# Fetching 13 of a pass's 782 chunks row by row from SyncE in a graph network kernel

**Trace summary.** One profiled execution on the slowest core, in us unless ns is written; L12 is line 12 of the kernel. 1 busy time (PEld: TensorE's weight loads), 2 busy tenths in 40 slices (PEclk: granted clock), 3 DMA queues, 4 the chain that ended last, 5 costly groups with the idle time before them and its releaser, 6 DMA issues.

```text
span 4086.2 us, 37708 instructions
## 1 busy us (share of the span) xinstructions
PE 3077.6 (75%) x12631; PEld 2327.2 (57%) x12631; DVE 864.0 (21%) x1213; ACT 428.3 (10%) x1119; POOL 2967.4 (73%) x3144
## 2 busy tenths in 40 slices
PE   1767777677667677767779899889986778777877
PEld 1555555555455555555556666666664566666665
DVE  5121112111111111111112222222221222222221
ACT  3000000000000000000001111111111111111111
POOL 3777777777677777777767777777756777777775
PEclk6787888888788888888879999999997888888888
DMA  8333333333333333333334444444433333333332
GB/s 211 112 112 112 112 112 112 111 113 112 92 111 113 112 112 111 112 113 111 111 102 125 124 125 127 124 125 125 127 94 95 112 112 111 112 111 113 112 112 86
DMA packets 215515, 469.36 MB, mean 115 GB/s; under 512 B 59817, under 2 KB 114722, under 8 KB 215334
## 3 DMA queue, kind: packets, MB, share of 16 engines
q0 software_dynamic: 150144, 410.19, 35.0%
q1 hardware_dynamic: 62754, 55.51, 4.7%
q10 hardware_dynamic: 2436, 1.20, 0.1%
HBM read 428.28 MB, written 38.40 MB: 114 GB/s over the span
## 4 chain that ended last, share of the span: by engine, by line
POOL 71%; issue 23%; PE 3%; DMA 1%; ACT 1%; DVE 1%; ACTq 0%; POOLq 0%; SPq 0%; DVEq 0%
POOL ring L571 71%; PE ps L970 2%; DMA ring<-h_dram,idx 1%; ACT Hs L625 0%; PE pB L319 0%; DMA onehot<-in_dst_dram 0%; PE pD L343 0%; DVE lns L715 0%; DMA h_dram<-Hs 0%; PE pC L334 0%; DMA ring<-msg_dram,idx 0%; PE pA L312 0%; PE pD L344 0%; PE pB L320 0%; ACTq L597 0%
## 5 line engine op out<-in xcount | busy, mean ns | idle before, releaser
L970 PE MATMUL ps<-ring,onehot 128*125 x7200 | 2116.5, 443 | 943.8 <-DMA ring<-h_dram,idx 660.6
L571 POOL DMA_INDIRECT ring<-h_dram,idx x2346 | 2222.6, 947 | 808.5 <-issue 771.3
L970 PEld LDWEIGHTS ps<-ring,onehot 128*125 128x125 f32 x7200 | 1483.2, 218 | 1403.4 <-issue 1175.2
L571 POOL DMA_INDIRECT ring<-msg_dram,idx x782 | 741.7, 948 | 280.9 <-issue 237.3
L803 DVE SCALAR_TENSOR_TENSOR onehot<-dstf,bound,pI 128x2250 f32<-128x2250 f32 x200 | 511.5, 2558 | 55.4 <-issue 55.4
L375 ACT COPY tT<-pA 128x500 f32<-128x500 f32 (+1 forms) x200 | 104.7, 523 | 2539.2 <-PE pA L312 2539.2
L428 DVE TENSOR_SCALAR aggn<-ps,rdeg 125x256 f32<-125x256 f32 x150 | 72.6, 484 | 863.3 <-PE ps L970 861.5
L434 DVE SCALAR_TENSOR_TENSOR Hs<-pB,Hs 125x256 f32<-125x256 f32 x100 | 42.5, 425 | 687.6 <-PE pB L320 687.6
L319 PE MATMUL pB<-wl,tT 128*125 128x256 f32 x600 | 183.4, 435 | 2.4 <-ACT tT L375 2.4
L319 PE MATMUL pB<-wr,tT 128*125 128x256 f32 x600 | 174.1, 418 | 0.0
L319 PEld LDWEIGHTS pB<-wl,tT 128*125 128x125 f32 x600 | 131.7, 220 | 29.0 <-issue 3.0
(11 more groups left out here) (128 smaller groups left out, 1226.6 us busy)
## 6 DMA issues: line engine op xcount, KB each, us to landing
ring<-h_dram,idx POOLq DMA_INDIRECT x2346, 2.8
ring<-msg_dram,idx POOLq DMA_INDIRECT x782, 2.8
h_dram<-Hs SPq DMA_DIRECT2D x100, 112.0 KB
msg_dram<-scr SPq DMA_DIRECT2D x50, 224.0 KB
xt<-in_x_dram SPq DMA_DIRECT2D x50, 125.0 KB
Hs<-in_x_dram SPq DMA_DIRECT2D x10, 560.0 KB
h_dram<-Hs SPq DMA_DIRECT2D x10, 560.0 KB
out_dram<-scr SPq DMA_DIRECT2D x50, 112.0 KB
```

The source lines that it names most:

```text
L571: g.indirect_dma_start(ring[:, (c % R) * W:(c % R) * W + D], None, table, bass.IndirectOffsetOnAxis(idx[:, c:c + 1], 0))\
L970: i = pe.matmul(ps[q][0:TN, 0:n], onehot[:, q, j, :], ring[:, bass.ds(offs[j], n)], start=(j == 0), stop=(j == J - 1))
```

**Starting point.**

- median time: 4086.9 us
- profiled execution: 4088.02 us, span 4086.2 us
- TensorE matmul busy: 3077.6 us (75%)
- GpSimd busy: 2967.4 us (73%)
- VectorE busy: 864.0 us (21%)
- ScalarE busy: 428.3 us (10%)
- chain that ended last: GpSimd 71%, issue 23%, TensorE 3%
- issue to landing of a gather: 2.8 us
- mean granted TensorE clock: 0.856

**Reference program.**

```python
def gnn0(h, src, dst):                       # h = relu(layernorm(x)), h[0] = mask_embed
    deg = maximum(segment_sum(ones, dst), 1)
    for i in range(3):
        agg = segment_sum(h[src], dst) / deg
        z = agg @ Wl[i] + b[i] + h @ Wr[i]
        z = (z - rmean[i]) * rsqrt(rvar[i] + 1e-5) * gamma[i] + beta[i]
        if i != 2: z = relu(z)
        h = z + h
    return h

def gnn1(h, src, dst, rel):                  # h = relu(layernorm(x + gnn0)), rel is 0 or 1
    # message of an edge: two relu layers with W_rel[rel], applied to h[src]
    agg = segment_sum(message(h[src], rel), dst)
    i, f, g, o = split(agg @ W_ih.T + b_ih + b_hh)
    c = sigmoid(i) * tanh(g); hn = sigmoid(o) * tanh(c)
    return relu(relu(hn @ W1.T + b1) @ W2.T + b2) @ W3.T + b3
```

**Patch.** Every 58th chunk, 13 in each pass, is no longer gathered by GpSimd. SyncE fetches it with 128 DMAs of one row each, whose addresses come from registers that it loads, 16 at a time, from a table `sidx` in SBUF. These chunks use ring slots 64 and 65 in turn, two slots that lay idle on this path. SyncE begins a pass when all stores of the pass before have landed, as GpSimd does, and waits for a slot's last reader. VectorE builds a table of the chunks' slots and copies 18 entries of it per tile in the first pass. The stores, the reads of x and the late weights are issued by ScalarE. To make room, `lns` and `lnm` move into `tT`. The diff, with the small parts of the setup cut:

```diff
@@ -38,6 +38,10 @@
 FG = 16
 FGROUPS = -(-CHUNKS // FG)
 FROW0 = RPAD - FG
+ROWS_EVERY = 58
+ROW_CHUNKS = list(range(ROWS_EVERY - 1, CHUNKS, ROWS_EVERY))
+NRC = len(ROW_CHUNKS)
+ROW_SEMS = 8
 PER_TILE = E / P / TILES
 SPREAD, SLACK = 0.05, 2.0
 assert TN * TILES == N and FGROUPS * FG <= CP and FROW0 * W >= TILES * W and LASTE < P
...
@@ -64,11 +68,24 @@
     return g % (R // GRP) if g < MAIN else R // GRP + g - MAIN
 
 
+def gathered(cs):
+    return 16 * len([c for c in cs if c not in ROW_CHUNKS])
+
+
 def rows_count(L, c):
     mine = rows_sem(c)
-    whole = sum(16 * len(cs) for cs in GROUPS_OF if rows_sem(cs[0]) == mine)
-    so_far = sum(16 * len(cs) for g, cs in enumerate(GROUPS_OF) if rows_sem(cs[0]) == mine and g <= GROUP_OF[c])
+    whole = sum(gathered(cs) for cs in GROUPS_OF if rows_sem(cs[0]) == mine)
+    so_far = sum(gathered(cs) for g, cs in enumerate(GROUPS_OF) if rows_sem(cs[0]) == mine and g <= GROUP_OF[c])
     return L * whole + so_far
+
+
+def row_slot(m):
+    return R + m % (RPAD - R)
+
+
+def row_count(L, m):
+    mine = [i for i in range(NRC) if i % ROW_SEMS == m % ROW_SEMS]
+    return 16 * P * (L * len(mine) + mine.index(m) + 1)
 
 
 def last_reader(c):
...
@@ -488,29 +512,28 @@
             sp.wait_ge(s_tab, 1)
             for to, frm in early_w:
                 sp.dma_start(to, frm).then_inc(s_early, 16)
-            for to, frm in late_w:
-                sp.dma_start(to, frm).then_inc(s_late, 16)
             general = flag_of(sp)
+            sp.wait_ge(s_sidx, 2)
             with sp.If(general == 0):
+                sp.wait_ge(s_h0, 32 * STEPS)
                 for L in range(LAYERS + 1):
-                    for t in range(TILES):
-                        k = L * TILES + t
-                        if L == LAYERS - 1 and t == 0:
-                            for u in range(2):
-                                sp.dma_start(xt[0:TN, u, :], x[u * TN:(u + 1) * TN, :]).then_inc(s_xt[u], 16)
-                        if L == LAYERS - 1:
-                            if t + 2 < TILES:
-                                sp.wait_ge(s_add, t + 1)
-                                sp.dma_start(xt[0:TN, t % 2, :], x[(t + 2) * TN:(t + 3) * TN, :])\
-                                    .then_inc(s_xt[t % 2], 16)
-                            sp.wait_ge(s_y2c, t + 1)
-                            store_rows(sp, msg_nrd, msg[:, k % 2, :, :], t, s_st[k % 2])
-                        else:
-                            sp.wait_ge(s_new, k + 1)
-                            if L < LAYERS:
-                                store_rows(sp, H[L + 1], Hs[:, t * D:(t + 1) * D], t, s_st[k % 2])
-                            else:
-                                store_rows(sp, out, ot[:, k % 2, :], t, s_st[k % 2])
+                    if L > 0:
+                        sp.wait_ge(s_st[0], 32 * TILES // 2 * L)
+                        sp.wait_ge(s_st[1], 32 * TILES // 2 * L)
+                    table, nodes = (H[L], N) if L < LAYERS else (MSG, 2 * N)
+                    flat = table.rearrange("(a n) d -> a (n d)", a=1)
+                    for m, c in enumerate(ROW_CHUNKS):
+                        if m >= RPAD - R:
+                            sp.wait_ge(s_agg, L * TILES + last_reader(ROW_CHUNKS[m - (RPAD - R)]) + 1)
+                        at = row_slot(m) * W
+                        for p0 in range(0, P, 16):
+                            _, rows = nc.values_load_multi_w_load_instructions(
+                                sidx[m:m + 1, L // LAYERS, p0:p0 + 16], engines=(mybir.EngineType.SP,),
+                                min_val=0, max_val=(nodes - 1) * D,
+                                skip_runtime_bounds_check_because="the indices of the edges' sources")
+                            for u in range(16):
+                                sp.dma_start(ring[p0 + u:p0 + u + 1, at:at + D], flat[:, bass.ds(rows[u], D)])\
+                                    .then_inc(s_row[m % ROW_SEMS], 16)
                 for q in range(2):
                     sp.wait_ge(s_st[q], 32 * (LAYERS + 1) * TILES // 2)
             with sp.If(general > 0):
...
@@ -565,6 +589,8 @@
                     table, idx = (H[L], idx0) if L < LAYERS else (MSG, idx1)
                     freed = -1
                     for c in range(CHUNKS):
+                        if c in ROW_CHUNKS:
+                            continue
                         if c >= R and last_reader(c - R) > freed:
                             freed = last_reader(c - R)
                             g.wait_ge(s_agg, L * TILES + freed + 1)
...
@@ -605,6 +631,10 @@
             a.wait_ge(s_pad, 3)
             for table in tables:
                 edge_ends(*table)
+            for k, of in enumerate((src, rel)):
+                a.dma_start(sidx[:, k, :], of[0:NRC * ROWS_EVERY * P]
+                            .rearrange("(m c e) -> m c e", c=ROWS_EVERY, e=P)[:, ROWS_EVERY - 1, :])\
+                    .then_inc(s_sidx_in, 16)
             a.wait_ge(s_e_src, 48)
             a.copy(ef_src, ei_src).then_inc(s_f_src, 1)
             for turned, frm, to, done in ((s_t_src, (pA, pB), idx0, s_idx0), (s_t_msg, (pC, pD), idx1, s_idx1)):
...
@@ -636,6 +666,13 @@
                     for t in range(TILES):
                         k = L * TILES + t
                         q = k % 2
+                        if L == 1 and t == 1:
+                            a.wait_ge(s_off, TILES)
+                            for to, frm in late_w:
+                                a.dma_start(to, frm).then_inc(s_late, 16)
+                        if L == LAYERS - 2 and t == TILES - 2:
+                            for u in range(2):
+                                a.dma_start(xt[0:TN, u, :], x[u * TN:(u + 1) * TN, :]).then_inc(s_xt[u], 16)
                         ready(a, s_z, k - 1)
                         act_turned(a, L, k, q)
                         if L == LAYERS - 1:
...
@@ -645,16 +682,29 @@
                             act_turned_h(a, t)
                             ready(a, s_y2, t)
                             act_y1(a, t)
+                            if t + 2 < TILES:
+                                a.wait_ge(s_add, t + 1)
+                                a.dma_start(xt[0:TN, t % 2, :], x[(t + 2) * TN:(t + 3) * TN, :])\
+                                    .then_inc(s_xt[t % 2], 16)
                             a.wait_ge(s_st[q], 32 * (k // 2))
                             act_y2(a, t, q)
-                        if L == LAYERS:
+                            a.wait_ge(s_y2c, t + 1)
+                            store_rows(a, msg_nrd, msg[:, q, :, :], t, s_st[q])
+                        elif L < LAYERS:
+                            a.wait_ge(s_new, k + 1)
+                            store_rows(a, H[L + 1], Hs[:, t * D:(t + 1) * D], t, s_st[q])
+                        else:
                             ready(a, s_hid, t)
                             act_gates(a, k, t)
                             ready(a, s_w2, t)
                             act_w1(a, t)
                             ready(a, s_w3, t)
                             act_w2(a, t)
+                            a.wait_ge(s_new, k + 1)
+                            store_rows(a, out, ot[:, q, :], t, s_st[q])
             with a.If(general > 0):
+                for to, frm in late_w:
+                    a.dma_start(to, frm).then_inc(s_late, 16)
                 for L in range(LAYERS + 1):
                     if L == LAYERS - 1:
                         a.wait_ge(s_late, N_LATE)
...
@@ -759,20 +809,26 @@
             step(v.tensor_tensor(drift, drift, drift, ALU.mult))
             step(v.reduce_sum(fl[:, 3:4], far_off, axis=AX.X))
             step(v.tensor_copy(srow[:, :], first_of))
-            poff_t = poff[:, :].rearrange("p (t j) -> p t j", j=JP)
-            step(v.tensor_tensor(poff_t, jtab, first_of.unsqueeze(2).to_broadcast([1, TILES, JP]), ALU.add))
             own()
             step(v.scalar_tensor_tensor(span, limit, SLACK, drift, ALU.add, ALU.is_lt))
-            step(v.tensor_scalar(poff[:, :], poff[:, :], R - 1, None, ALU.bitwise_and))
             own()
             step(v.reduce_sum(fl[:, 4:5], span, axis=AX.X))
-            step(v.tensor_scalar(poff[:, :], poff[:, :], float(W), None, ALU.mult))
             own()
             step(v.reduce_sum(fl[:, 5:6], fl[:, 0:5], axis=AX.X))
             own()
             step(v.tensor_scalar(flags[:, :], fl[:, 5:6], 0.0, None, ALU.is_gt))
+            v.wait_ge(s_slot, 1)
+            step(v.tensor_scalar(slot_of, slot_of, R - 1, None, ALU.bitwise_and))
+            v.wait_ge(s_sidx_in, 32)
+            step(v.scalar_tensor_tensor(sidx[:, 1, :], sidx[:, 1, :], float(N), sidx[:, 0, :], ALU.mult, ALU.add))
+            own()
+            step(v.tensor_scalar(slot_of, slot_of, float(W), None, ALU.mult))
+            for k in range(2):
+                v.tensor_scalar(sidx[:, k, :], sidx[:, k, :], float(D), None, ALU.mult).then_inc(s_sidx, 1)
             own()
```

(31 more changed lines are left out.)

**Forecast.** GpSimd's gather issue was taken as the bound: 52 gathers fewer x 1.25 us take 65 us off the path, with moved and added work hidden and pauses unchanged. Forecast 4025 us, range 4012 to 4150 us.

**Effect.** New time over old: 0.9847, so faster.

| | before | after |
|---|---|---|
| median | 4086.82 us (4086.72 to 4089.15) | 4024.94 us (4022.42 to 4027.65) |
| runs | 4 | 4 |
| ratio to before | | 0.9847, 95% interval 0.983 to 0.9864 |
| span of the profiled execution | 4086.2 us | 4025.5 us |

The account below looks back on a forecast made before the run.

Parts of the forecast that it names:

- The bound: GpSimd, all four passes: one gather issued every 1.25 us sets the time, so gathers removed come off the end.
- The sum: Four passes: 13 gathers fewer in each, 52 x 1.25 = 65 us, all on the path.
- the pause between passes stays: Between passes: GpSimd's pause for the last stores was to remain; no change in time was forecast.
- SyncE's pace: SyncE's 1664 one-row transfers per pass: estimated 0.42 to 0.57 us a row, just inside the 0.56 us allowed.
- break-even: SyncE's row fetch: the cost per row, near 0.58 us, at which the kernel would equal the one before.
- the strongest rival: SyncE sets each pass: at 0.65 us a row near 4500 us, at 0.6 about 4240; slower by over 0.2%: 0.32.
- Slots: SyncE's ring slots: two suffice, since one comes free about 87 gathers before its next chunk is needed.
- Stores on ScalarE: Stores and reads of x moved to ScalarE, 10% busy: two issues a tile, which should hide.

**Why the prediction was right.**

**The bound.** The prediction said that GpSimd's even pace of one gather per 1.25 us sets the time, so that each gather taken from it comes off the end. This held and is the main cause of the outcome: 52 gathers fewer, and the kernel takes 4024.94 instead of 4086.82 us. With everything of the change kept, but the 13 chunks of a pass gathered by GpSimd again, it took 4095.22 us beside 4093.45 us of the kernel before, no gain at all. With nobody fetching them it took 4024.86 us, the time of the changed kernel. So the gathers are all of the gain and the row transfers cost nothing.

The Trainium skill, "DMA: Bandwidth & Descriptors", section "Issuing engines are not separate DMA queues", says that starting transfers from several engines saves only the sequencer's time to start them. This case agrees: the DMA engines' mean busy share stood at 38% in layer 1 before and at 40% after, and what was saved was 1.25 us of GpSimd per chunk. Here that was the time of the kernel.

**The sum.** 52 gathers x 1.25 = 65 us was forecast as removed, and the spans show 60.7 us. Layers 0 and 1 and the last pass gained 15.8, 16.5 and 15.8 us, the setup 1.7 us that was not forecast, and layer 2 only 10.8 us. The step that was off is "the pause between passes stays": it held twice (17.70 to 17.74 us, 16.48 to 16.08 us), but at the end of layer 2 it grew from 42.94 to 48.37 us. The timelines of TensorE at that place show why. Before (start, duration, instruction, idle before):

```profile
3029.54 1.70 PE L970 MATMUL ps<-ring,onehot 128*125 x4 [3.48 <-DMA ring<-h_dram,idx]
3031.03 1.91 PE L343 MATMUL pD<-wrel,scr 128*125 128x256 f32 x4
3032.87 0.92 PE L344 MATMUL pD<-brelr,ones 1*125 1x256 f32 x2
3033.72 1.13 PE L343 MATMUL pD<-wrel,scr 128*125 128x256 f32 x4
3034.78 0.69 PE L344 MATMUL pD<-brelr,ones 1*125 1x256 f32 x2
3035.40 1.56 PE L970 MATMUL ps<-ring,onehot 128*125 x6
```

After:

```profile
2979.62 2.06 PE L1035 MATMUL ps<-ring,onehot 128*125 x4 [3.57 <-DMA ring<-h_dram,idx]
2981.48 1.91 PE L367 MATMUL pD<-wrel,scr 128*125 128x256 f32 x4
2983.32 1.21 PE L368 MATMUL pD<-brelr,ones 1*125 1x256 f32 x2
2984.46 2.07 PE L367 MATMUL pD<-wrel,scr 128*125 128x256 f32 x4
2986.46 1.21 PE L368 MATMUL pD<-brelr,ones 1*125 1x256 f32 x2
2987.60 2.92 PE L1035 MATMUL ps<-ring,onehot 128*125 x6
```

Both waited about 3.5 us for a gather and then ran slowly: four L343 or L367 matmuls took 1.91 us. Before, the second set was back at 1.13 us; after, it took 2.07 us, and six aggregation matmuls took 2.92 instead of 1.56 us. From the end of that wait to the last tile's block of matmuls, 11.4 us went by before (3029.54 to 3040.97) and 15.7 us after (2979.62 to 2995.30): 4.3 of the 5.4 us. TensorE's granted clock is the cause: from the end of the wait it was 0.66 for 5 us and then 1.00 before, and 0.50 for 10 us after. In the kernel with all chunks gathered by GpSimd again, TensorE had no such wait there, its clock stayed at 1.00, and the pause was 44.59 us. Another 1.0 us is a cost of the move to ScalarE: it now issues the two message stores of the last but one tile before it copies the last tile's turned rows, and TensorE's wait for that copy went from 0.81 to 1.77 us. It was 1.77 us too with all chunks gathered by GpSimd again, so it belongs to the stores and not to the rows. The remaining 0.1 us is the sum of smaller differences of either sign. The sum alone gave 4022 us, and the forecast of 4025 us lay 3 us above it without a term that said why. That 4025 us met the measured 4024.94 us to a tenth is luck: the 5.4 us lost at the end of layer 2 and the 1.7 us won in the setup were in no term.

**SyncE's pace.** The open term, what one row costs SyncE, was put at 0.42 to 0.57 us, with a budget of 0.56 and break-even near 0.58. It was made of the 0.30 to 0.34 us of a transfer with a fixed address and 0.1 to 0.25 us for register work and loads, and no row stood behind the second number. Measured were 0.473 us: 0.39 us from row to row (0.22 us for the issue, 0.03 for each of two register instructions, the rest gaps between them), and about 1.3 us more at every 16th row for the load of the next 16 indices, 0.08 us a row. The break-even is borne out by the kernel with 16 chunks a pass on SyncE. There its rows took 0.478 us each, 978.0 us of layer 0, and the next pass began 36.7 us later; the kernel took 4171.75 us, 1.0199 times the kernel before. With that tail, 1664 rows equal the kernel before's 999.6 us of layer 0 at (999.6 - 1.2 - 36.7) / 1664 = 0.578 us, where 1.2 us is the time from the first gather to the first row. So SyncE had 0.10 us a row to spare, about 170 us a pass, and the outcome named as the strongest rival, SyncE setting each pass, needed a row that costs more than 0.578 us. The prices that the prediction gave this rival do not follow from its own terms: 1082 + 30 us against 995 us in each of four passes gives about 4555 us and not 4500 us, and at 0.6 us a row the same sum gives about 4220 us and not 4240 us. No run tested either.

**Slots.** Two slots were said to suffice, and they did: SyncE waited 371.7 us in all for a slot to come free, but TensorE never waited for SyncE's rows.

**Stores on ScalarE.** They were said to hide behind its other work. They did, but for the 1.0 us above.

**What to carry to other kernels.**

When an engine's instruction issue is the bound and another sequencer idles, hand over as much as the idle one can issue within the same stretch. What decides is whether the idle one is done with its last unit before that unit is needed, and not how many times slower it is per unit. Here SyncE needed 61 us for a chunk that costs GpSimd 1.25 us, and it still paid, because 13 x 61 us fit into a pass. The edge is near and steep: 13 chunks gained 1.5%, and 16 lost 2% against the kernel before. 15 chunks gained no more than 13 in these runs, although SyncE still kept up; there each gather of GpSimd took 0.2% longer, and why is open.

**What the runs showed of the hardware.**

A one-row transfer of 1 KB with its address from a register costs SyncE about 0.39 us from start to start, and a load of 16 indices from SBUF into registers takes 1.24 us in the median (988 to 1848 ns over 416 loads). 6656 such transfers beside 3076 gathers did not slow the gathers: they started 1.2500 us apart in layer 1 with them and 1.2501 us apart without.

GpSimd's gathers have a pace of 1.2500 us in some executions and 1.2527 us in others, with and without SyncE's rows beside them. That is 8 us in a kernel of 4090 us, more than the 2.4 us by which the first four runs of the kernel before differed, and about what lies between the two groups of its later seven runs (4082.86 to 4084.74 and 4093.45 to 4097.59 us). What sets the pace is not known.

A 3.5 us wait of TensorE cost more than itself, because the granted clock was lower behind it. In windows of 5 us from the end of that wait near the end of layer 2 (columns: window, its length, busy us and count of TensorE, its weight loads, VectorE, ScalarE, GpSimd, then granted clock, DMA share, GB/s), the kernel before:

```profile
3029.00:3034.00 5.00, 4.46 (x11) 2.95 (x12) 2.47 (x2) 0.00 (x0) 3.78 (x4) 0.66 0.36 105
3034.00:3039.00 5.00, 5.00 (x25) 3.83 (x25) 0.57 (x1) 1.17 (x2) 0.95 (x1) 1.00 0.36 104
```

The kernel after:

```profile
2979.00:2984.00 5.00, 4.38 (x10) 2.96 (x10) 2.03 (x2) 0.00 (x0) 3.78 (x5) 0.50 0.37 105
2984.00:2989.00 5.00, 5.00 (x11) 2.80 (x10) 1.01 (x1) 0.60 (x1) 0.66 (x1) 0.50 0.18 52
2989.00:2994.00 5.00, 5.00 (x20) 4.13 (x19) 0.00 (x0) 0.57 (x1) 0.00 (x0) 0.70 0.18 51
```

0.50 is the lower level, 1.2 GHz, and 1.00 the upper, 2.4 GHz. TensorE was busy all through the stretch at 0.50, once the wait had ended. The kernels with nobody fetching the chunks and with 15 of them on SyncE showed the same stretch of about 11 us after waits of 3.86 and 3.36 us, so it does not hang on SyncE's rows. Why the kernel before came back sooner after 3.48 us is not settled.
